# Local attention in a software pipeline: where a query factor is applied, which engine copies one value tile, and when the normed rows are turned

**Profile.** One profiled execution on the slowest core, in us unless ns is written; L12 is line 12 of the kernel. 1 busy time (PEld: TensorE's weight loads), 2 busy tenths in 40 slices (PEclk: granted clock), 3 DMA queues, 4 the chain that ended last, 5 costly groups with the idle time before them and its releaser, 6 DMA issues. The chain is left out here.

```text
span 831.2 us, 23783 instructions
## 1 busy us (share of the span) xinstructions
PE 707.4 (85%) x7870; PEld 527.1 (63%) x7870; DVE 669.2 (81%) x1987; ACT 581.0 (70%) x1750; POOL 497.3 (60%) x554
## 2 busy tenths in 40 slices
PE   5899999999998763798266768999999999999783
PEld 3666767667668762788155435677777667676663
DVE  5788888888885865455379899999999999999674
ACT  3688888898881100477144568999999999999751
POOL 4755545555552587233677588777777777777411
PEclk9999999999999965699678889999999999999998
DMA  8554444444420057233110000000000000000010
GB/s 215 166 209 166 172 173 173 173 166 168 167 106 2 14 178 236 75 111 104 51 43 25 1 20 15 15 15 15 15 15 15 14 15 15 15 15 15 15 34 26
DMA packets 64579, 66.05 MB, mean 79 GB/s; under 512 B 13787, under 2 KB 51278, under 8 KB 64334
## 3 DMA queue, kind: packets, MB, share of 16 engines
q1 hardware_dynamic: 62414, 60.36, 22.8%
q0 software_dynamic: 2048, 4.20, 1.7%
HBM read 17.55 MB, written 23.00 MB: 49 GB/s over the span
## 5 line engine op out<-in xcount | busy, mean ns | idle before, releaser
L714 POOL TENSOR_TENSOR scratch<-scratch 128x256 f32<-128x256 f32 (+1 forms) x128 | 105.7, 826 | 108.1 <-DVE scratch L1759 108.1
L937 ACT ACTIVATE scratch<-psum,scratch 128x256 f32<-128x256 f32 x256 | 117.5, 479 | 3.6 <-DVE scratch L1777 3.6
L1091 ACT ACTIVATE scratch<-psum,scratch 128x128 f32<-128x128 f32 x256 | 115.7, 496 | 4.0 <-DVE scratch L2109 3.8
L841 POOL TENSOR_TENSOR scratch<-scratch,mhalf 128x16 f32<-128x16 f32 x32 | 93.6, 2926 | 0.0
L831 POOL TENSOR_TENSOR big<-big 128x512 f32<-128x512 f32 x64 | 80.8, 1273 | 0.0
L863 POOL TENSOR_TENSOR scratch<-scratch 128x512 f32<-128x512 f32 x32 | 33.3, 1040 | 53.3 <-DVE scratch L2117 53.3
L1091 ACT ACTIVATION_READ_ACCUMULATOR scratch<-psum,scratch 128x1 f32 x256 | 62.4, 244 | 0.0
L1215 PE MATMUL psum<-scratch 128*64 128x256 f32 x480 | 62.1, 379 | 0.0
L1770 DVE TENSOR_TENSOR psum<-psum,causal 128x512 f32<-128x512 f32 x64 | 44.7, 699 | 20.4 <-PE psum L1239 20.1
L1239 PE MATMUL psum<-scratch 64*128 64x128 f32 (+1 forms) x512 | 59.2, 350 | 0.0
L1265 PE MATMUL psum<-scratch 128*64 128x256 f32 (+1 forms) x512 | 55.7, 338 | 2.2 <-DVE scratch L1765 2.2
(11 more groups left out here) (286 smaller groups left out, 2122.8 us busy)
## 6 DMA issues: line engine op xcount, KB each, us to landing
routed_in<-zfill SPq DMA_DIRECT2D x64, 256.0 KB, 2.3
scratch<-w_qkv SPq DMA_DIRECT2D x60, 193.0 KB, 2.2
scratch<-xT SPq DMA_DIRECT2D x60, 128.0 KB, 2.1
big<-big SPq DMA_DIRECT2D x32, 128.0 KB, 2.3
scratch<-routed_in SPq DMA_DIRECT2D x47, 64.0 KB, 1.8
routed_out<-scratch SPq DMA_DIRECT2D x23, 128.0 KB, 1.8
big<-in_L_ffn_W SPq DMA_DIRECT2D x1, 2048.0 KB, 8.5
stream<-in_L_attn_resid_pre SPq DMA_DIRECT2D x4, 256.0 KB, 3.5
```

Of the source, the lines that this page charges most:

```text
L714: pool.tensor_tensor(y, y, rs[s][:, t, :].unsqueeze(2).to_broadcast([P, 2, n]), ALU.mult).then_inc(b_p, 1)
L841: pool.tensor_tensor(o, ss[:, :, j * H1:(j + 1) * H1], half, ALU.pow).then_inc((f_rq, f_rk)[j], 1)
L937: last = act.activation(pr[s][:, t, h, :], scores_of(s)[:, h, t * S:(t + 1) * S], ACT.Exp, bias=nb[s][:, 2 * t + h:2 * t + h + 1], accum_o ...
L1091: last = act.activation(p1[a][:, h, t, :], bank(SCORES[a][h])[:, t * P:(t + 1) * P], ACT.Exp, bias=nb1[a][:, h, t:t + 1], scale=rq8[m % 2] ...
```

**Starting point.**

| | before |
|---|---|
| median of 3 runs | 834.83 us (833.29 to 836.69) |
| profiled execution, its time | 832.97 us |
| its span | 831.2 us |
| PE (TensorE) busy | 707.4 us, 85% |
| DVE (VectorE) busy | 669.2 us, 81% |
| ACT (ScalarE) busy | 581.0 us, 70% |
| POOL (GpSimd) busy | 497.3 us, 60% |
| 620 to 660 us: PE, DVE, ACT, POOL busy of 40 | 39.19, 38.16, 38.05, 30.43 us |
| granted TensorE clock, 540 to 780 us | 1.00 |

**Reference program.**

```python
def _layer(x, wqkv, qs, ksc, wo, lg, lb, w1, b1, w2, b2):
    h = shift_token(x)
    q, k, v = jnp.split(h @ wqkv, 3, axis=-1)      # 8 heads of 64
    q = l2norm(q) * qs
    k = l2norm(k) * ksc
    q, k = rotary_xpos(q, k)
    o = local_attention(q, k, v)     # softmax(8 * q @ k.T, window of 64 and the one before) @ v
    x = x + o @ wo
    h = shift_token(x)
    h = (h - mu) / jnp.sqrt(var + 1e-05) * lg + lb
    a, g = jnp.split(h @ w1 + b1, 2, axis=-1)
    return x + (a * jax.nn.gelu(g, approximate=False)) @ w2 + b2
for l in range(DEPTH):               # DEPTH = 2
    x = _layer(x, ...)
```

**Patch.** The factor 8 of the queries is now part of the squares: ScalarE squares the queries with a scale of 0.125, so that the inverse root comes out eight times larger, and the floor of the query norms is divided by 64. GpSimd writes that result straight into `rq8`; VectorE's `query_scales`, with its two small multiplies, is gone, and the maximum is negated in the reduction. The values of token tile 0 are copied out of PSUM by VectorE, ahead of `gate`, where ScalarE copied them before, and ScalarE copies tile 1 alone. TensorE turns the normed rows (`turn_normed`) ahead of the scores of head pair 1, where it turned them behind them. Left out below are the lines that name the semaphores.

```diff
@@ -373,9 +373,8 @@
         pt1 = [from_scratch(2, 2, TB, P) for _ in range(2)]
         ssx = from_scratch(TB, 2 * H1, 2)
         ss = from_scratch(TB, 2 * H1)
-        rqk = from_scratch(TB, 2 * H1)
+        rk1 = from_scratch(TB, H1)
         rq8 = two(from_scratch, TB, H1)
-        nrq8 = two(from_scratch, TB, H1)
         mx1, nb1, sm1, rs1 = ([from_scratch(2, TB) for _ in range(PAIRS1)] for _ in range(4))
         oT1 = two(from_scratch, PAIRS1, S)
         xm = two(from_scratch, TB, D)
...
@@ -835,9 +834,9 @@
                 if not live(m):
                     return
                 pool.wait_ge(f_ss, m * 2 + 2 - j)
-                if j == 0 and later(m):
-                    pool.wait_ge(f_rq8, m)
-                o = rqk[:, :, j * H1:(j + 1) * H1]
+                if j == 0 and later(m - 1):
+                    pool.wait_ge(f_e, m * 4 - 4)
+                o = (rq8[m % 2], rk1)[j]
                 pool.tensor_tensor(o, ss[:, :, j * H1:(j + 1) * H1], half, ALU.pow).then_inc((f_rq, f_rk)[j], 1)
 
             def scale_keys(m):
...
@@ -847,7 +846,7 @@
                 pool.wait_ge(f_add, m * 4 + 2)
                 for t in range(TB):
                     kk = qk[m % 2][t][:, INNER:].rearrange("p (h k) -> p h k", h=H1)
-                    last = pool.tensor_tensor(kk, kk, rqk[:, t, H1:].unsqueeze(2).to_broadcast([P, H1, DH]), ALU.mult)
+                    last = pool.tensor_tensor(kk, kk, rk1[:, t, :].unsqueeze(2).to_broadcast([P, H1, DH]), ALU.mult)
                 last.then_inc(f_kn, 1)
 
             def ln_rstd(m):
...
@@ -1059,15 +1058,15 @@
                 act.wait_ge(f_qk, m * 4 + i + 1)
                 if later(m * 4 + i - 1):
                     act.wait_ge(f_rot, m * 4 + i - 1)
-                act.activation(sq1[i % 2], bank(QK_BANK[i]), ACT.Square).then_inc(f_sq, 1)
-
-            def value_out(m, t):
-                if not live(m):
-                    return
-                act.wait_ge(f_vps[t], m + 1)
+                act.activation(sq1[i % 2], bank(QK_BANK[i]), ACT.Square, scale=1.0 if i < 2 else 0.125).then_inc(f_sq, 1)
+
+            def value_out(m):
+                if not live(m):
+                    return
+                act.wait_ge(f_vps[1], m + 1)
                 if later(m * 2 - 2):
                     act.wait_ge(f_z, m * 2 - 2)
-                act.activation(v1[m % 2][:, t, :], bank(V_BANK[t]), ACT.Copy).then_inc(f_v[t], 1)
+                act.activation(v1[m % 2][:, 1, :], bank(V_BANK[1]), ACT.Copy).then_inc(f_v[1], 1)
 
             def turned_out(m, half_):
                 if not live(m):
...
@@ -1136,8 +1135,7 @@
                 square(n + 1, 1)
                 expo(n - 1, 2)
                 gelus(n - 3)
-                value_out(n - 1, 0)
-                value_out(n, 1)
+                value_out(n)
                 square(n + 1, 2)
                 probs_out(n - 1, 0)
                 probs_out(n - 1, 1)
...
@@ -1672,8 +1670,8 @@
                 turn_qk(n - 1, 1)
                 turn_x(n + 1)
                 project1(n, 3)
+                turn_normed(n - 3)
                 scores1(n - 1, 1)
-                turn_normed(n - 3)
                 scores1(n - 1, 0)
                 ffn_out(n - 4)
                 project1(n + 1, 0)
...
@@ -2061,7 +2059,8 @@
             def fixed_parts():
                 for s in range(3):
                     dve.memset(hT[s][64:P, 0:1], 0.0)
-                dve.memset(ssx[:], 1e-24)
+                dve.memset(ssx[:, :, 0:H1, :], 1e-24 / 64)
+                dve.memset(ssx[:, :, H1:2 * H1, :], 1e-24)
                 dve.memset(hg[64:P, 2, :], 1.0)
                 dve.drain().then_inc(const_ready, 1)
 
...
@@ -2091,22 +2090,16 @@
                 dve.tensor_reduce(ss[:, :, j * H1:(j + 1) * H1], ssx[:, :, j * H1:(j + 1) * H1, :], AX.X, ALU.max
                                   ).then_inc(f_ss, 1)
 
-            def query_scales(m):
-                if not live(m):
-                    return
-                dve.wait_ge(f_rq, m + 1)
-                if later(m - 1):
-                    dve.wait_ge(f_e, m * 4 - 4)
-                dve.tensor_scalar(rq8[m % 2][:], rqk[:, :, 0:H1], 8.0, None, ALU.mult)
-                dve.tensor_scalar(nrq8[m % 2][:], rqk[:, :, 0:H1], -8.0, None, ALU.mult).then_inc(f_rq8, 1)
-
             def neg_max(m, a):
                 if not live(m):
                     return
                 dve.wait_ge(f_s, m * 4 + RANK[a] + 1)
-                dve.tensor_reduce(mx1[a][:], scores_both(a).rearrange("p h (t n) -> p h t n", t=TB), AX.X, ALU.max)
+                dve.tensor_reduce(mx1[a][:], scores_both(a).rearrange("p h (t n) -> p h t n", t=TB), AX.X, ALU.max,
+                                  negate=True)
                 dve.drain()
-                dve.tensor_tensor(nb1[a][:], mx1[a][:], nrq8[m % 2][:, :, 2 * a:2 * a + 2].rearrange("p t h -> p h t"),
+                if a == 1:
+                    dve.wait_ge(f_rq, m + 1)
+                dve.tensor_tensor(nb1[a][:], mx1[a][:], rq8[m % 2][:, :, 2 * a:2 * a + 2].rearrange("p t h -> p h t"),
                                   ALU.mult).then_inc(f_nb, 1)
 
             def normalise1(m, a):
...
@@ -2127,6 +2120,14 @@
                 if later(m):
                     dve.wait_ge(f_z, m * 2 + half_ - 1)
                 dve.tensor_copy(turned_probs_half(half_, 1), turned_probs(half_, 1)).then_inc(f_pt1, 1)
+
+            def value_out(m):
+                if not live(m):
+                    return
+                dve.wait_ge(f_vps[0], m + 1)
+                if later(m * 2 - 2):
+                    dve.wait_ge(f_z, m * 2 - 2)
+                dve.tensor_copy(v1[m % 2][:, 0, :], bank(V_BANK[0])).then_inc(f_v[0], 1)
 
             def residual_mid(m):
                 if not live(m):
...
@@ -2205,13 +2206,13 @@
                 rotate(n, 1)
                 stats_mid(n - 3)
                 normalise1(n - 2, 2)
+                value_out(n - 2)
                 gate(n - 4)
                 normed_mid(n - 3)
                 probs_out(n - 2, 0)
                 rotate(n, 2)
                 norm_floor(n, 1)
                 probs_out(n - 2, 1)
-                query_scales(n - 1)
                 neg_max(n - 1, 1)
                 neg_max(n - 1, 0)
                 rotate(n, 3)
```

More of the change, by code:

```diff
@@ L386, in build_program @@
         UNITS = LAYERS * B
-        (f_xT, f_hT, f_qk, f_sq, f_rot, f_add, f_ss, f_rk, f_kn, f_rq, f_rq8, f_tr, f_trs,
+        (f_xT, f_hT, f_qk, f_sq, f_rot, f_add, f_ss, f_rk, f_kn, f_rq, f_tr, f_trs,
          f_s, f_nb, f_e, f_p, f_r, f_pp, f_t, f_pt0, f_pt1, f_z, f_zsb, f_wo, f_xm, f_sh, f_var, f_rstd, f_hn,
```

**Estimate beforehand.** The prediction took the chain between nearly full engines in local attention as the bound: scores 0.75 us late, 0.35 us of it swallowed, about 0.4 us per step, 6 us over 15 steps, giving 840.5 us (834 to 845.5).

**Outcome.** New time over old: 1.0173, so slower.

The change made the kernel slower: 850.36 us median of four runs (847.98 to 852.36) against 834.58 us (833.29 to 836.69), a ratio of 1.0173 with a 95% interval of 1.0147 to 1.0199. That is 15.8 us, where 6 us had been forecast.

A forecast was written before the change was run, and what follows sets the result against it.

The forecast's parts named there:

- TensorE's one visible wait: In local attention, 0.35 us per step for exponentials before pair 3's scores; bounds any gain at about 5.6 us.
- lie off the chain: VectorE's saved 1.3 us comes after the scores are released; ScalarE's saved 0.54 us becomes idle time before its next square.
- How late VectorE becomes: VectorE waits 0.34 us more and copies about 0.6 us, so gate through the probability copy moves back about 0.9 us.
- The scores of head pair 0 were to start 0.75 us later: The late probability copy frees their banks late, so they begin 0.75 us later against the projection starting the chain.
- the 0.35 us wait for exponentials is swallowed: TensorE's delay in local attention absorbs its 0.35 us wait before pair 3's scores, so a step grows about 0.4 us.
- the forecast's 15 steps: The growth of about 0.4 us per step in local attention was counted over 15 full steps, giving 6 us.
- the forecast's sum: Pair 0's scores 0.75 us later, with the 0.35 us wait for exponentials swallowed: a step grows by about 0.4 us.

**Why the prediction was wrong.**

Point by point:

- **The direction was right, the size was not.** 840.5 us was forecast, within 834 to 845.5; 850.36 us was measured, a loss of 15.8 us in place of 6.
- **That the change can win nearly nothing: right.** The forecast gave TensorE's one visible wait, 0.35 us per step, as the bound of any gain, and said that the multiplies taken off VectorE and the copy taken off ScalarE lie off the chain. With the value copy back on ScalarE and all else of the change kept, the kernel took 834.92 us, a ratio of 0.999 to the kernel before.
- **How late VectorE becomes: right.** The copy waits for the projection of the values and then delays `gate` and all behind it by about 0.9 us; `gate` started 1.68 us behind the projection in place of 0.72 us. The scores of head pair 0 were to start 0.75 us later against the projection; they started 7.26 us behind it in place of 6.51 us, just 0.75 us later.
- **The step that failed: "the 0.35 us wait for exponentials is swallowed".** The sum was 0.75 us less 0.35 us, so 0.4 us per step; the step grew by 0.85 us, from 20.26 to 21.11 us. The term of 0.35 us assumed that ScalarE keeps its time while TensorE is late, so that a TensorE that comes later to the scores of head pair 3 finds the exponentials ready. ScalarE was late by as much as TensorE and more. The forecast followed VectorE's delay to one bank of PSUM, that of pair 0's scores, and skipped three earlier read-outs on VectorE's list: `gate` holds the banks of the second half of the probability turn, `normed_mid` and the copy of half 0 of the turned probabilities hold banks of the turn of queries and keys. After the change TensorE stood 0.56 us for `gate` and 0.24 us for `normed_mid` in each step, and ScalarE began to read the turned queries and keys 0.94 us later against the projection (4.78 us in place of 3.84 us). From there to the scores of pair 3 ScalarE's list has no gap that could take this in: 7.21 us before (659.51 to 666.72 us), 7.11 us after (647.96 to 655.07 us). TensorE still waited 0.44 us for exponentials, not zero. With the copy alone moved to VectorE it waited 0.35 us, as before the change.
- **The number of steps was a smaller matter.** By the forecast's 15 steps, 0.85 us would have made 12.8 us and a time of 847.6 us, outside its range already. The rest is told below as open.

**The main cause** is therefore the place of the value copy in VectorE's list: ahead of the three read-outs for whose banks TensorE's turns wait, at the head of the chain that leads by way of ScalarE to the exponentials. Seven kernels show it; a step is the median of thirteen, and the last column runs from the start of the projection of the values to the start of pair 3's scores, median of the steps from 540 to 780 us:

| kernel | median us | step us | projection to pair 3 us |
|---|---|---|---|
| before | 834.58 | 20.26 | 11.03 |
| the change | 850.36 | 21.11 | 11.88 |
| before, with the value copy on VectorE and nothing else | 852.70 | 21.20 | 11.97 |
| the change, the copy one place later, behind `gate` | 845.13 | 20.80 | 11.56 |
| the change, the value copy on ScalarE | 834.92 | 20.21 | 10.98 |
| that, with the turned probabilities of half 0 copied twice | 847.55 | 20.90 | 11.66 |
| that, with the turned probabilities of half 1 copied twice | 838.25 | 20.50 | 11.27 |

In every row the step is 9.23 or 9.24 us longer than the last column: whatever delay reaches the scores of pair 3 is paid in full.

That the place counts, and not only the load, is shown by the last two rows, in which VectorE has the same extra copy of about 0.7 us per step. Ahead of the second half of the turn of queries and keys it made the step 0.69 us longer, its whole length, and the time 12.6 us. Two operations further on, where it holds TensorE just ahead of pair 0's scores, it made the step 0.29 us longer and the time 3.3 us or less (it was measured on another chip, where the kernel before took 1.2 us more). In that second kernel TensorE stood 0.66 us per step, no less than in the first (0.56 us), but the wait for exponentials, 0.44 us, was gone from the list of waits. So the forecast's sum, TensorE's wait less the slack, comes out roughly for a delay at that place (0.66 less 0.44 is 0.22 us, 0.29 us measured); the value copy's delay sits ahead of it, where it also makes the exponentials late. By the steps the place is worth 0.40 us of 0.69 us, some 6 us in 16 units. The totals differ by more than that, and those two profiles don't say why.

The kernel's waits for banks are the program's own semaphores. The Trainium skill, in "PSUM — Partial Sum Buffer", section "PSUM bank collisions raise a hardware error", asks for a semaphore guard between engines by bank and quadrant of 32 partitions (by bank alone in the simple version), and not by address. The traces agree so far as they show TensorE going on 0.15 us behind the end of `gate`, and no run here leaves such a guard out.

What stays open: the profiled executions differ by 18.3 us, and local attention by 14.6 us of that. The 3.7 us ahead of it are explained in part at most. The last matmul of the block before local attention started at 473.9 us before, at 474.0, 474.1 and 475.4 us in the three kernels with the values on ScalarE, and at 476.9 to 477.7 us in the three with the copy on VectorE, one profile each, though the code up to there differs by one small fill of memory at most. Most of it was there by the end of the first block, whose last product with the values started at 255.0 us before, at 256.6 to 256.9 us with the values on ScalarE and at 257.8 to 260.1 us with the copy on VectorE. In the first 100 us the granted TensorE clock was 1.00 in the first four of these kernels and 0.98, 0.97 and 0.98 in the other three, with one or two stretches of 10 us at 0.83. So a part of what the profiles differ by is time at a lower clock, before the changed code runs; whether it belongs to the change or to these executions isn't known. Nor was it tried to shorten ScalarE's list between its read-out and the exponentials, so that this stretch lies on the chain is read from the trace and follows from the two doubled copies, and isn't shown by a cut of its own.

**What to carry to other kernels.**

When engines that run their lists in order are all over 90% busy, as here, work moved onto one of them delays what stands behind it in its list. So go through every later read-out of that list that another engine waits for, in order, and find the first that is held, not only the one that looks tight in the trace before. A wait that the trace shows as slack further on can be used only by a delay that doesn't also delay the engine it waits for. In this kernel, work taken off behind those read-outs (two multiplies per step) gave back at most 0.09 us per step, where work added ahead of them cost 0.9 us.

**What the runs showed of the hardware that was not expected.**

A few small VectorE operations took some five times their usual time and ended with a GpSimd operation. The timeline of the kernel after has the same 4-column multiply (L2102) with two lengths in one step; three of them, a GpSimd power and a GpSimd addition:

```profile
650.83 2.92 POOL L840 TENSOR_TENSOR scratch<-scratch,mhalf 128x16 f32<-128x16 f32 x1
...
652.21 0.16 DVE L2102 TENSOR_TENSOR scratch<-scratch 128x4 f32<-128x4 f32 x1
...
656.21 1.27 POOL L830 TENSOR_TENSOR big<-big 128x512 f32<-128x512 f32 x1
...
656.62 0.88 DVE L2102 TENSOR_TENSOR scratch<-scratch 128x4 f32<-128x4 f32 x1
...
659.96 0.16 DVE L2102 TENSOR_TENSOR scratch<-scratch 128x4 f32<-128x4 f32 x1
```

The slow one ended at 657.50 us and the GpSimd addition at 657.48 us. In the kernel before, the first of the two query multiplies, 16 columns, started at 641.53 us, took 1.24 us and ended at 642.77 us, while GpSimd's additions ended at 642.74 us. So most of the 1.24 us that the change took off VectorE looks like a wait for GpSimd and not like work: the second multiply, of the same 16 columns, took 0.26 us. The Trainium skill, in "SBUF — State Buffer", section "Who interferes with whom", says that a VectorE operation with two inputs in SBUF contends with a GpSimd operation that reads SBUF, for ports that are held exclusively. For the 4-column multiply, which has two inputs, the row of the addition agrees. That of the power doesn't: it reads SBUF too and ran from 650.83 to 653.75 us, and the multiply at 652.21 us took 0.16 us beside it. The 16-column query multiply has one input and so isn't a case of that sentence; of it the rows show only that the two ended together. No run here took a GpSimd operation away.
